# Projections of z13 and p3 by 64x128 tiles instead of 64x64 tiles

### Which function is being tuned?

```python
a, b_, c = LN(z1), LN(z2), LN(z3)          # over 64 channels, z1 = groupnorm(x)
z12 = lin(a, l1) * sigmoid(lin(a, g1))
z13 = lin(a, l2) * sigmoid(lin(a, g2))
p2  = lin(b_, l3) * sigmoid(lin(b_, g3))
p3  = lin(c, l4) * sigmoid(lin(c, g4))
t1 = einsum('bikc,bkjc->bijc', p2, z12)
t2 = einsum('bikc,bjkc->bjic', p3, z13)
z = elu(sigmoid(lin(a, g5)) * lin(LN(t1 + t2), l5))
x = x + z
```

### What does the change do?

The projection of a z13 or p3 unit had four matmuls for each of its 4 tiles: two halves of the channel rows (`h`) by two halves of the pixels (`px`), 64 rows and 64 weight columns each. Now it has two, with all 128 pixels as the columns of the weight operand, which is the form that p2 already used. The moving operand, 128 columns of the weights of the linear part and the gate, is the same. The transposes and everything else are as they were.

```diff
                     wait(pe, lin_r if unit - 2 < LIN_UNITS else gated, free)
-                    parts = ((0, slice(0, C)), (1, slice(C, P)), (0, slice(C, P)), (1, slice(0, C)))
                     for t in range(UNIT):
-                        for h, px in parts if by_halves(unit) else ((0, slice(0, P)), (1, slice(0, P))):
+                        for h in range(2):
                             half_rows = slice(h * C, (h + 1) * C)
-                            x = turned_ap(unit)[half_rows, t * P + px.start:t * P + px.stop]
+                            x = turned_ap(unit)[half_rows, t * P:(t + 1) * P]
                             w = view(W_OF[s][half_rows, :], h * C, [[TILE, 2], [1, C]])
-                            o = ps[px, at + h * BANK + t * P:at + h * BANK + (t + 1) * P]
+                            o = ps[:, at + h * BANK + t * P:at + h * BANK + (t + 1) * P]
                             ins = pe.matmul(o, x, w, start=True, stop=True)
                     ins.then_inc(proj, 1)
```

### What did one profiled run look like?

The page is one execution under the profiler, slowest core; times in us unless marked ns, Lnnn a source line. Parts: engine busy times, 40 slices in busy tenths (PEclk is TensorE's granted clock), DMA queues, the critical chain, the costliest instruction groups (busy, mean ns, idle before and its releaser), DMA issues.

```text
span 470.6 us, 12493 instructions; the slowest of 8 cores (463.8 to 470.6 us)
## 1 busy us (share of the span) xinstructions
PE 404.3 (86%) x4884; PEld 318.8 (68%) x4884; DVE 374.0 (79%) x940; ACT 278.2 (59%) x579; POOL 283.7 (60%) x247
## 2 busy tenths in 40 slices
PE   0688669996999879899998899898889898998993
PEld 0266559432355758678877799787778777998893
DVE  2899998787998753757777896299899996699795
ACT  0145763464767574778777444676667667233795
POOL 0599793420654649789940093089687780693496
PEclk9999798998999797999999999999999999998997
DMA  8999992299998563459666650255345521904875
GB/s 218 334 338 339 348 318 87 97 241 355 283 267 276 181 208 112 151 194 324 228 209 212 245 180 2 91 181 177 117 163 183 181 93 25 245 4 126 209 253 217
DMA packets 48753, 94.30 MB, mean 200 GB/s; under 512 B 18740, under 2 KB 35510, under 8 KB 41016
## 3 DMA queue, kind: packets, MB, share of 16 engines
q1 hardware_dynamic: 27448, 72.54, 48.1%
q10 hardware_dynamic: 21248, 20.97, 13.8%
HBM read 68.34 MB, written 25.17 MB: 199 GB/s over the span
## 4 chain that ended last, share of the span: by engine, by line
PE 53%; DVE 10%; ACT 8%; DMA 6%; POOL 5%; issue 5%; ACTq 1%; POOLq 0%; DVEq 0%
PE ps L620 18%; PE ps L645 12%; PE ps L635 7%; DVE arena L960 6%; PE ps L603 5%; PE ps L593 5%; DMA sg_d<-arena 2%; DMA arena<-z 2%; POOL arena L566 2%; ACT arena L865 2%; PE ps L697 2%; ACT arena L862 1%; PE ps L573 1%; POOL arena L504 1%; PE ps L763 1%
## 5 line engine op out<-in xcount | busy, mean ns | idle before, releaser
L495 POOL TENSOR_TENSOR arena<-arena 128x512 f32<-128x512 f32 x126 | 152.1, 1224 | 141.0 <-DVE arena L978 68.4
L620 PE MATMUL ps<-arena 64*64 64x128 f32 (+1 forms) x2560 | 115.0, 283 | 7.2 <-issue 5.7
L620 PEld LDWEIGHTS ps<-arena 64*64 64x64 f32 (+1 forms) x2560 | 92.2, 149 | 19.2 <-issue 12.4
L801 ACT ACTIVATE arena<-ps 128x512 f32<-128x512 f32 x96 | 57.4, 598 | 57.7 <-PE ps L620 48.3
L793 ACT ACTIVATE arena<-ps 128x512 f32<-128x512 f32 x128 | 76.2, 598 | 5.3 <-PE ps L593 2.2
L1026 DVE TENSOR_TENSOR arena<-ps,arena 128x512 f32<-128x512 f32 x76 | 51.9, 685 | 31.7 <-ACT arena L801 31.1
L1011 DVE TENSOR_TENSOR arena<-arena 128x512 f32<-128x512 f32 x73 | 72.7, 1006 | 1.1 <-POOL arena L495 0.9
L697 PE MATMUL ps<-arena 128*128 128x512 f32 x128 | 61.1, 617 | 6.8 <-ACT arena L865 6.8
L960 DVE BATCH_NORM_STATS2 arena<-arena 128x6 f32<-128x128 f32 x256 | 53.7, 281 | 11.6 <-DMA arena<-z 11.5
L498 POOL TENSOR_TENSOR arena<-arena 128x512 f32<-128x512 f32 x55 | 59.6, 1083 | 4.3
L645 PE MATMUL ps<-arena 128*128 128x128 f32 x512 | 58.2, 276 | 2.6 <-DVE arena L1026 1.4
(11 more groups left out here) (126 smaller groups left out, 480.4 us busy)
## 6 DMA issues: line engine op xcount, KB each, us to landing
arena<-z SPq DMA_DIRECT2D x24, 1024.0 KB, 7.3
arena<-x SPq DMA_DIRECT2D x16, 1024.0 KB, 21.2
x_cols<-arena ACTq DMA_DIRECT2D x16, 512.0 KB, 4.8
x_rows<-arena ACTq DMA_DIRECT2D x16, 512.0 KB, 6.4
arena<-x_cols SPq DMA_DIRECT2D x8, 1024.0 KB, 7.1
arena<-x_rows SPq DMA_DIRECT2D x8, 1024.0 KB, 5.0
sg_d<-arena ACTq DMA_DIRECT2D x16, 256.0 KB, 5.3
arena<-x_cols SPq DMA_DIRECT2D x16, 256.0 KB, 6.6
```

The costliest lines, as they stand in the source:

```text
L495: pool.tensor_tensor(x, x, factor_ap(unit, shift_p, shift_3, shift_x), ALU.add).then_inc(shifted, 1)
L620: ins = pe.matmul(o, x, w, start=True, stop=True)
L801: act.activation(dst, src, ACT.Sigmoid).then_inc(sig, 1)
```

### How long did it take before?

| | |
|---|---|
| time, median of 3 runs | 470.8 us (469.49 to 514.11) |
| the profiled execution's own time | 472.43 us |
| its span | 470.6 us (cores 463.8 to 470.6 us) |
| TensorE matmul busy | 404.3 us (86%) |
| TensorE weight load busy | 318.8 us (68%) |
| VectorE busy | 374.0 us (79%) |
| ScalarE busy | 278.2 us (59%) |
| GpSimd busy | 283.7 us (60%) |
| mean granted TensorE clock, by core | 0.962 to 0.982 |
| chain that ended last | TensorE 53%, VectorE 10%, ScalarE 8%, DMA 6% |

### What did the forecast say?

The prediction took TensorE as the limit of the z13 and p3 stretch, VectorE close behind. Longer units (3.2 to 7.0 us) less about 2.3 us of issue idle gave +0.9 to +4.7 us: 472.5 us, range 469.0 to 477.0 us.

### Did it help?

Faster: a run takes 1.3% less time than it did.

The changed kernel takes 464.79 us (median of 4 runs, 463.06 to 465.42) against 470.8 us for the kernel before in the same comparison (median of its three undisturbed runs; 472.19 us with a fourth, disturbed run of 514.11 us, which stays out of every ratio). The ratio is 0.9868 with a 95% interval of 0.9825 to 0.991: faster by 1.3%. A second comparison, on another occasion, gave 0.9861 (0.9824 to 0.9898).

What follows compares the result with a forecast made beforehand.

Steps and rivals of the forecast that it cites:

- Within 2%: Whole kernel: the time changes by no more than 2% either way, chance 0.91.
- what the instruction stream gives back: Ahead of z13 and p3 projection matmuls: about 2.3 us of 5.7 us TensorE idle time goes, with 48 records instead of 80.
- the price of the new loads: z13 and p3 projections: each unit becomes 0.05 to 0.11 us longer, by 64 units 3.2 to 7.0 us.
- TensorE sets the pace of the stretch: z13 and p3 stretch: TensorE limits at 1.44 us a unit; VectorE, with 92.4 us of work, is close behind.
- The idle time with cause issue: Ahead of z13 and p3 projection matmuls: TensorE stood 5.7 us with issue as only named cause, the instruction stream's price.
- Slower, if the half-row projections and transposes stop overlapping: z13 and p3 units: 0.2 us more each, 12.8 us, about 483.5 us; slower by over 2% had chance 0.06.

### Why was the prediction wrong?

The main cause of the measured gain is that TensorE no longer runs out of instructions. In the stretch of z13 and p3 it was stopped inside projections and transposes for 6.5 us a core (mean of eight), where nothing is waited for, each time until 1.8 to 2.9 us after a 16 KB block of its instructions had begun to move; after the change all its stalls are 0.7 us, and 0.3 us of them are of this kind. The stretch got 7.7 us shorter. Three things show the cause. First, 52 of the 54 stalls of before stand 250 records of loads and matmuls or a multiple apart, on all cores, which fits the ends of blocks of 256 instructions. Second, the kernel before with the data loads of this stretch cut to a sixteenth, its 64x64 tiles and instructions kept, had no such stall and took 466.41 us, against 465.3 us for the changed kernel with the same short loads. Third, with half of the tiles in the new form, 64 instead of 80 records of loads and matmuls a unit, the stalls were 2.0 us.

The forecast was 472.5 us with a range of 469 to 477 us, 0.9 to 4.7 us more than before and a change of less than 2% as the likeliest case; measured were 464.79 us, a ratio of 0.9868. Within 2% held, the direction and the range didn't. Two terms of the sum failed: what the instruction stream gives back (third point) and the price of the new loads (fourth point). Point by point:

- *TensorE sets the pace of the stretch, VectorE is close behind, a much quicker TensorE would win only a few microseconds.* Right. The changed TensorE can do a unit in 1.18 to 1.25 us where nothing holds it, but VectorE, busy for 20.00 of 20.00 us, holds the median step at 1.45 us, and the wait ahead of ScalarE's sigmoid, which ended at TensorE before, ends at VectorE. The gain above that comes from the stalls, which these busy times don't tell.
- *The idle time with cause issue is the price of the instruction stream.* Right in kind. Of the stalls of 0.3 us or more, 52 of 54 lay inside a projection or the transposes of a unit, where nothing is waited for, and all went away when only data traffic was taken away.
- *About 2.3 us of it should go, in proportion to 80 and 48 records.* This step failed, in its size: late steps fell by 7.1 us, not 2.3 us. Two errors are in it. The 5.7 us counted only the gaps ahead of projection matmuls on one core; all late steps together cost 9.0 us a core. And the loss wasn't proportional: the stalls inside projections and transposes fell from 6.5 to 0.3 us with 40% fewer records. The likely reason, argued and not measured, is that a stall is only what is left of the delay of a block once the instructions at hand are used up. A block of 256 instructions (20 blocks of 16 KB moved for the 5,120 records of the stretch) was spent in 4.6 us (256/80 by 1.43), and a 1 MB data load took 5.0 us from issue to landing; now a block lasts 7.7 us (256/48 by 1.45). Both times are estimates from these counts and steps.
- *A unit becomes 0.05 to 0.11 us longer, 3.2 to 7.0 us in all.* This step failed too. The unit became 0.025 us longer in the median, 1.5 us in all, and for another reason, as VectorE now holds it. TensorE's own step got shorter: from the first load of a projection to the transposes it takes 0.94 us where nothing holds it (311.81 − 310.87), not the 1.09 us that the forecast took and not the 1.04 us of before. The 1.09 us were read off the p2 stretch, where the transposes have the form 128x128. A change between tile forms costs a gap: 0.12 us where the 128x128 matmul was added, 0.17 us between 64x64 and 64x128. The kernel before pays the 0.17 us in each unit, also where ScalarE's copy ended 0.9 to 2.3 us earlier; the changed one has weights of 64x128 throughout the stretch. In its regular units TensorE still stands 0.18 us ahead of the transposes, but those begin 0.12 us after ScalarE's copy has ended and so wait for it. 12 short steps a core gave 2.1 us back. The Trainium skill, "TensorEngine Tiling (Array Packing)", section "Tiling Modes", says that changing the tiling mode, and not just the tile, drains TensorE. The traces agree, with 0.12 to 0.17 us between groups of loads of different form and none between the projection's loads and the transposes' loads where both are 64x128 and nothing is waited for (311.81 us, before the end at 311.87 us).
- *Slower, if the half-row projections and transposes stop overlapping.* It didn't happen: the median unit grew by 0.025 us, not 0.2 us, and where TensorE isn't held up the transposes' loads start before the projection's have ended (311.81 us against 310.87 + 1.00 us).

The sum as it was: −7.1 us of late steps, −2.1 us of short steps, +1.5 us of regular ones, together −7.7 us, by which the stretch got shorter.

What stays open: why it takes 1.8 to 2.9 us from the start of a block (whose own record lasts about 1 us) until TensorE goes on, and what held up the blocks of 22 of the 54 stalls, which did not move at the end of a load. A quicker TensorE may also hide part of a late block behind its wait for VectorE; the run that was to test this, with a matmul added to each unit, slowed TensorE too far (1.76 us a unit, no stalls). And the number of instructions was never changed alone, with form and step kept; what the runs vary is the data traffic alone (stalls 6.5 to 0 us) and instructions together with form.

### What carries over to other kernels?

Where matmuls of a few tens of nanoseconds follow each other, count instructions per microsecond, not only array time: an idle time inside a group without waits, beside long data transfers, may be a late instruction block, as it was here. Look whether it ends shortly after a packet of the instruction queue and comes at equal distances in the instruction stream. Here it shrank faster than the instruction count. Don't judge a mixture by its ends: half of the new form kept a third of the stalls (2.0 of 6.5 us) and the gap of 0.17 us between two forms in each unit, with a step of 1.49 us, so that it won nothing (470.98 us, 1.0009 of before). Before reading the price of a step from another stage, look at whether its neighbours have the same tile form there.

### What did the runs show of the hardware that was not expected?

- Instruction blocks of 16 KB share the DMA engines with data and can be held up by it. In the kernel before, blocks of one core started in the last 0.2 us of a 1 MB load at 329.99, 349.81 and 375.28 us, and TensorE then stood until 332.22, 352.05 and 377.54 us, for 1.88, 0.90 and 1.72 us; the longest stall of any core was 2.0 us. With the data loads cut to a sixteenth no stall of 0.3 us was left.
- From the start of the block it took 1.8 to 2.9 us until TensorE resumed, in each of 54 stalls (block at 329.99 us, loads again at 332.22 us). 52 of them stand at distances of 250 records or a multiple.
- 32 weight loads of 64x64 took 0.86 us and 16 of 64x128 took 1.00 us, but with equal forms around them the unit of the second is the shorter one where nothing else holds it, 1.18 against 1.43 us.
- A single 128x128 matmul amid 64x128 work cost TensorE 0.54 us a unit, 0.30 us of its own loads and two gaps of 0.12 us. The median unit went from 1.45 to 1.76 us and the kernel from 0.987 to 1.023 of before.
